# Heads taken out of the pair table by ScalarE, ahead of VectorE's sums

## The diff under test

ScalarE copies each head of the pair table into `by_head` (eight slots of 125 x 625, sources side by side). Six heads are copied before its first exponential; after that each turn of its loop copies head n+6. VectorE's sum waits for the copy and reads it. The next pair table is fetched when all eight heads of its buffer have been copied, where it was when they had been summed. GpSimd also signals that its copies of the scatter indices are done, and SyncE waits for that before it loads the first pair table. The second softmax is unchanged.

```diff
+                sp.wait_ge(indices_done, 1)          # in edges_sp, last
...
+                pool.wait_ge(idx_ok, last * 2 + 3)   # in edges_pool, last
+                pool.sem_inc(indices_done, 1)
...
+            if H > 1:
+                by_head = sb("by_head", [P, H, N], F32, attend)
+                apart = sem("apart")
...
-                        sp.wait_ge(sum_ok, (t - 1) * H)
+                        sp.wait_ge(apart if H > 1 else sum_ok, (t - 1) * H)
...
             def attend_act(act):
+                def take_apart(n):
+                    t, h = divmod(n, H)
+                    if h == 0:
+                        act.wait_ge(pair_in[t % 2], 32 * (t // 2 + 1))
+                    if t:
+                        act.wait_ge(sum_ok, n - H + 1)
+                    nc.scalar.copy(by_head[:, h, :], pair[:, t % 2, :, h]).then_inc(apart, 1)
...
+                FIRST = LEAD + 2
+                if H > 1:
+                    for n in range(FIRST):
+                        take_apart(n)
                 for n in range(AHEAD):
                     exps(n)
                 for n in range(HEADS):
                     t, h = divmod(n, H)
+                    if H > 1 and n + FIRST < HEADS:
+                        take_apart(n + FIRST)
                     if n + AHEAD < HEADS:
                         exps(n + AHEAD)
                     copy_turned(n)
...
                 def sums(n):
                     t, h = divmod(n, H)
-                    if h == 0:
+                    if H > 1:
+                        dve.wait_ge(apart, n + 1)
+                    else:
                         dve.wait_ge(pair_in[t % 2], 32 * (t // 2 + 1))
...
-                    nc.vector.tensor_tensor_reduce(prob[:, n % RING, :], pair[:, t % 2, :, h], lin_row[0:P, h, :],
+                    table = by_head[:, h, :] if H > 1 else pair[:, t % 2, :, h]
+                    nc.vector.tensor_tensor_reduce(prob[:, n % RING, :], table, lin_row[0:P, h, :],
```

More of the change, by code:

```diff
@@ L819, in graph_layers @@
             scattered = [sem(f"scattered{k}{u}") for u in range(G)]
-            landed, lin_in = sem(f"landed{k}"), sem(f"lin_in{k}")
+            landed, lin_in, indices_done = sem(f"landed{k}"), sem(f"lin_in{k}"), sem(f"indices_done{k}")
             A_PAIR = 1 if H > 1 else 2
```

## What the kernel has to compute

```python
def gatv2(x, src, dst, Ws, bs, Wd, bd, attn):      # first call: attn is 8 x 96, second: 1 x 768
    H, D = attn.shape
    fs = (x @ Ws + bs).reshape(-1, H, D)
    fd = (x @ Wd + bd).reshape(-1, H, D)
    e = jax.nn.leaky_relu(fs[src] + fd[dst], 0.2)
    logits = jnp.einsum('ehd,hd->eh', e, attn)
    m = jax.ops.segment_max(logits, dst, num_segments=N)
    ex = jnp.exp(logits - m[dst])
    denom = jax.ops.segment_sum(ex, dst, num_segments=N)
    alpha = ex / denom[dst]
    return jax.nn.elu(jax.ops.segment_sum(alpha[:, :, None] * fs[src], dst, num_segments=N))

h = layer_norm(gatv2(x, ...).reshape(N, 768) + x, ln1_w, ln1_b)
out = layer_norm(gatv2(h, ...).reshape(N, 768), lno_w, lno_b)     # then residual sums and the experts
```

## Where the time went without the edit

| what | value |
|---|---|
| median of three runs | 2083.24 us |
| profiled execution, its own time | 2097.78 us |
| span of the profiled execution | 2096.2 us |
| PE, DVE, ACT, POOL busy, share of the span | 86%, 62%, 39%, 38% |
| first softmax, from its first sum to the last weighing of a head | 562.5 to 663.8 us |

### One profiled run, no edit

The page is one execution under the profiler, slowest core; times in us unless marked ns, Lnnn a source line. Parts: engine busy times, 40 slices in busy tenths (PEclk is TensorE's granted clock), DMA queues, the critical chain, the costliest instruction groups (busy, mean ns, idle before and its releaser), DMA issues. The chain is left out here.

```text
span 2096.2 us, 35463 instructions
## 1 busy us (share of the span) xinstructions
PE 1792.4 (86%) x8050; PEld 1317.7 (63%) x8051; DVE 1305.3 (62%) x1847; ACT 822.1 (39%) x1795; POOL 790.2 (38%) x848
## 2 busy tenths in 40 slices
PE   2788799999386799999966499999999998999997
PEld 1555577777376457777744376766776665667665
DVE  6985588888598334555544783656445756457562
ACT  4330367777364114333311232334323444335431
POOL 3320156666212005665641355333433332433332
PEclk9898899999688899999987689999999999999999
DMA  9500031111450302211112421677624788647753
GB/s 294 143 4 1 26 91 43 41 39 43 113 138 1 128 2 61 39 40 37 40 22 65 165 101 19 170 248 236 209 45 136 241 291 281 229 149 242 247 198 103
DMA packets 104999, 247.49 MB, mean 118 GB/s; under 512 B 37471, under 2 KB 38229, under 8 KB 104196
## 3 DMA queue, kind: packets, MB, share of 16 engines
q1 hardware_dynamic: 64850, 200.10, 29.4%
q10 hardware_dynamic: 18720, 28.09, 5.0%
q0 software_dynamic: 21376, 18.62, 4.6%
HBM read 219.62 MB, written 30.43 MB: 119 GB/s over the span
## 5 line engine op out<-in xcount | busy, mean ns | idle before, releaser
L1617 PE MATMUL psum<-w,work 128*128 128x384 f32 x1344 | 451.3, 494 | 19.7 <-ACT work L1720 19.7
L862 POOL DMA_INDIRECT logit_tab<-logit,idx x352 | 339.3, 964 | 244.2 <-issue 86.3
L1617 PEld LDWEIGHTS psum<-w,work 128*128 128x128 f32 x1344 | 257.0, 193 | 193.2 <-issue 31.2
L896 PE MATMUL psum<-fs_hi,pick 125*128 x704 | 250.2, 355 | 56.3 <-issue 28.4
L1291 DVE TENSOR_TENSOR w_lo<-w_in_rows,w_hi 128x1536 fp32r<-128x1536 f32 x96 | 196.8, 2079 | 109.8 <-ACT w_hi L1288 109.2
L896 PE MATMUL psum<-fd_hi,pick 125*128 x704 | 256.0, 364 | 0.0
L992 DVE SCALAR_TENSOR_TENSOR relu<-psum,attn_s 128x768 f32<-128x768 f32 x176 | 161.5, 955 | 139.8 <-PE psum L896 121.8
L896 PE MATMUL psum<-fd_lo,pick 125*128 x704 | 239.8, 341 | 0.0
L896 PE MATMUL psum<-fs_lo,pick 125*128 x704 | 239.4, 340 | 0.0
L1476 POOL PARTITION_BROADCAST all_rows<-row x112 | 198.4, 1771 | 99.0 <-DMA row<-in_L_ffn_ln_b 60.3
L1288 ACT CAST w_hi<-w_in_rows 128x1536 fp32r<-128x1536 f32 x96 | 138.7, 1481 | 179.2 <-DMA w_in_rows<-in_L_ffn_fc_w 171.6
(11 more groups left out here) (334 smaller groups left out, 2647.2 us busy)
## 6 DMA issues: line engine op xcount, KB each, us to landing
w_in_rows<-in_L_ffn_fc_w SPq DMA_DIRECT2D x96, 768.0 KB, 6.1
w<-in_L_ffn_fc_w SPq DMA_DIRECT2D x96, 768.0 KB, 5.1
rows<-row_tab ACTq DMA_DIRECT2D x92, 256.0 KB
logit_tab<-absent SPq DMA_DIRECT2D x5, 2187.5 KB
pair<-logit_tab SPq DMA_DIRECT2D x5, 2187.5 KB
logit_tab<-logit,idx POOLq DMA_INDIRECT x352
weights<-in_L_gnn_W1s SPq DMA_DIRECT2D x1, 2304.0 KB
weights<-in_L_gnn_W1d SPq DMA_DIRECT2D x1, 2304.0 KB
```

The costliest lines, as they stand in the source:

```text
L862: nc.gpsimd.indirect_dma_start(logit_tab[k], bass.IndirectOffsetOnAxis(ap=idx[:, u:u + 1], axis=0), logit[:, u, :], None).then_inc(scatter ...
L896: last = nc.tensor.matmul(psum[0:EB, to + lo:to + hi], pick[:, i, v, side * EB:(side + 1) * EB], parts[side][half][:, bass.ds(tiles[2 * (i ...
L1617: last = nc.tensor.matmul(bank[3 + b][:, 0:HALF], hT[:, c, :], w2[:, c, b * HALF:(b + 1) * HALF], start=(c == 0), stop=(c == KF - 1))
```

## Expected

VectorE was taken to set the first softmax's pace: 19.4 us off its sums, less 3.9 for the second table, leaves 15.5; with ScalarE nearly full, about 3 remain, giving 2080 us, range 2068 to 2089.

## On the chip

Change in run time: +0.57%.

The changed kernel takes 2095.47 us (median of seven runs, 2094.05 to 2103.84) against 2086.78 us for the kernel before in the same comparison (seven runs, 2082.63 to 2091.58). The medians differ by 8.7 us; the ratio over all these runs is 1.0057, 95% interval 1.0039 to 1.0075, which is 11.9 us of 2086.78 (8.1 to 15.7). The profiled execution of the kernel before, 2097.78 us, lies 11 us above that median, so the two spans (2096.2 and 2093.6 us) say nothing here; the first softmax is compared by its own length.

What follows compares the result with a forecast made beforehand.

Steps and rivals of the forecast that it cites:

- The bottleneck before: First softmax: VectorE sets the pace, each head costing it a sum and a weighing back to back, hardly idling.
- The sums' gain: VectorE's 40 sums in the first softmax: about 0.49 us less each, 19.4 us in all.
- the second pair table: It reaches VectorE only at 575.65, so the first eight heads' gain, 3.9 us, is lost and 15.5 us remain.
- The price of a copy: ScalarE's 40 new copies in the first softmax: about 1.0 us each, between 0.7 (side by side) and 1.2 (strided).
- The idle time: ScalarE idles 42.9 us in the first softmax after its first start; copies would fill 40 us of it.
- The way to a slower time: ScalarE copies of 1.3 us or more: 52 us against 42.9 idle, stage about 7 us longer, 2090 us; slower 0.15.
- The other explanation: Follow-up runs' rival: copies' place in ScalarE's queue and waits hooked to them cost the time; no chance given.

## Looking back

### Why the prediction was wrong: a copy that costs twice, and a gain worth a third of its sum

The forecast was 2080 us, about 3 us faster; the changed kernel takes 2095.47 us, 0.57% more than the kernel before. Two terms of its sum failed: the price of a copy on ScalarE, which the copies' stride of eight floats raised above the estimate, and the idle time of ScalarE, not all of which copies could fill. The gain of faster sums was overrated as well.

**The bottleneck before: right.** The prediction had VectorE set the pace of the first softmax. Before the change it was busy 102.98 of 114.7 us there, ScalarE 63.25.

**The sums' gain: right in size per sum, wrong on the path.** The prediction took 0.49 us from each of 40 sums, 19.4 us in all; the median sum did fall from 1289 to 810 ns. It then took off 3.9 us for the second pair table and held that about 11 us could show in the time if the copies were cheap; how 15.5 became 11 it did not work out. These 11 us were too many. With no copies at all and the sums reading data side by side, the stage shortened by 7.3 us, because VectorE ran into three things just behind it: the second table (4.6 us more waiting, near the 3.9 foreseen), the ELU made by GpSimd and ScalarE (8.5 us more), exponentials (1.6 us). With cheap copies in place 3.2 us were left, no more than single executions can differ. The prediction had seen the ELU hold VectorE once, for 1.81 us, but had not asked how that wait grows at each of five tiles.

**The price of a copy: the step that decided it.** The prediction estimated 1.0 us between 0.7 us (data side by side) and 1.2 us (0.5 us more, the extra that VectorE pays on the same stride). A copy took 1.23 us from start to start, 1370 ns recorded in the median. When the copies read data side by side, and nothing else differed, it was 0.62 us from start to start ((3.78 - 0.70) / 5 for the first six), 727 or 752 ns recorded in the median, without or with sums that read the copies. So 1.2 us, which the prediction had weighed and set aside, was the right price, and ScalarE's turn became 2.57 us where VectorE's had been 1.95. The main cause of the slower time is this: forty copies that read every eighth float, with a table load of 1.3 us, added 47.7 us to ScalarE's busy time, and the stage (from the first read of a table to the last finish of rows) grew from 114.7 to 126.0 us. Taking the stride alone out of the copies brought it to 111.5 us.

**The idle time: counted as if all of it could be used.** The prediction held 40 us of copies against 42.9 us of idle time; the 2.9 us left over match the about 3 us that it forecast as gain, for which it gave no other sum. ScalarE takes its instructions in their order: the first sum was done at 564.5 us, and the first exponential still waited behind six copies and the table load until 571.09. It also waits for turned blocks (7.7 us) and, at the end, for the ELU of the last tile (6.5 us); of 51.4 us idle in the whole stage 36.4 were filled. So 47.7 us of work met 36.4 us of room, 11.3 too few, where the prediction had 2.9 to spare. Of these 14.2 us, 6.4 are the price of the copies (46.4 us in place of 40), 1.3 the table load, and 6.5 the idle time that could not be used (36.4 in place of 42.9).

**The way to a slower time: right in kind, too small.** The prediction named copies of 1.3 us or more, the stage 7 us longer and 2090 us. Its own balance gives 9.1 us there (52 - 42.9), and at 1.2 us a copy it gives a loss of 5 us (48 - 42.9), where it wrote that nothing is gained. The stage grew by 11.3 us. A part of this it had not priced: with six copies ahead of the first exponential, that one starts at 571.09 in place of 563.84, and the first weighing 3.4 us later (571.94 against 568.52). In that delay is a table load of ScalarE, 1.28 us at 569.80: before, it ran at 544.43 while ScalarE waited for data, and now it stands behind the copies.

**The other explanation, that the copies' place in the queue costs the time whatever a copy takes: excluded as main cause.** Copies that read data side by side and that nothing used, in the same places of the queue with the same waits, lengthened the stage by 2.0 us and the kernel by 0.24% (0.06% to 0.41%). That much is order, waits, the moved table load and forty short copies together; the runs don't split it further. The new signal and the later release of the tables' buffers delayed no table: ScalarE waited for the first table alone, whose transfer was issued at 549.18 us, 549.24 before.

### What to carry to other kernels

Moving a strided read to another engine moves its price too, and the new engine may pay more (here 0.61 us more a pass on ScalarE, 0.49 on VectorE): cost the copy on the engine that will do it, and where no row shows that engine on that stride, let the range reach to twice the time on data side by side (here 1.23 us against 0.62). Before counting what a faster step gains, list what each waiter would wait for next (the next table, the side chain of each tile). Idle time of an engine that works in order is not all free room: of 51.4 us, 36.4 were filled here, and the stage grew.

### What the runs showed of the hardware

- ScalarE slows down on floats 32 bytes apart: 727 ns to 1370 ns for 125 x 625, 0.62 to 1.23 us from start to start, a factor of 2.0. VectorE's sum goes from 806 to 1289 ns in the median, a factor of 1.6, with a second operand side by side. The Trainium skill, in "Advanced Engine Details and Errata", section "SBUF Cachelines", says that SBUF has lines of 16 bytes and that reads which hit a new line each time pay a penalty. Both engines' rows agree that there is a penalty, with the sizes measured here; that a line has 16 bytes no run here tests.
- The Trainium skill, in "ScalarE: Activation LUTs", section "What ACT_TABLE_LOAD costs", gives an ACTIVATE with immediate scale and bias 186 ns and 0.833 ns an element, which makes an estimate of 707 ns for 625 elements. The copies (COPY in the profile) of data side by side come close to it, 696 ns the fastest and 727 the median; the strided ones take nearly twice that, 1370 ns.
- When ScalarE never idles, the recorded durations of its instructions creep up while the pace stays: a copy shows 1.34 us at 575.78 and 1.51 us at 614.99, while the turns stay 2.55 to 2.59 us from start to start, except the one that also holds the ELU's exponential. After a gap of 0.93 us at 618.15 the next copy is back at 1.35 us. Differences of starts are the better price.
